# Attention prologue of a four-part layer: transposes on TensorE, slots of two tiles, query weights head by head

### What does this kernel compute?

```python
# x: (8, 4096, 1024) float32, one sequence per core
x = x + attn_a(layernorm(x), proj_q, proj_k, proj_v, proj_o)
x = x + ffn(layernorm(x), w_gate, w_up, w_down)
x = x + attn_b(layernorm(x), Wk, bk, Wv, bv, ln_g, ln_b, Wo, bo)   # quaternion memory
x = x + ffn(layernorm(x), w_gate, w_up, w_down)

def attn_a(x, proj_q, proj_k, proj_v, proj_o):    # 8 query heads of 128, one K and one V of 128
    Q = einsum('bnd,hdk->bhnk', x, proj_q)
    K = einsum('bmd,dk->bmk', x, proj_k)
    V = einsum('bmd,dv->bmv', x, proj_v)
    O = einsum('bhnm,bmv->bhnv', softmax(einsum('bhnk,bmk->bhnm', Q, K)), V)
    return einsum('bhnv,hdv->bnd', O, proj_o)
```

### What does the change do?

The DMA transposes are gone. The prologue runs in 19 slots of two tiles (`u`): TensorE transposes each tile in eight 128x128 pieces against an identity into bf16 views of one PSUM tile (`psT`, in the banks of `psL[1]`), ScalarE copies the even tile to `xT` and VectorE the odd one. Statistics' inverse roots and means are taken for two tiles in one instruction. K is projected in the odd slots, V in two halves; ScalarE now copies K, V and Q out of PSUM. One query head is projected in each of the slots 7 to 14, and its weights are loaded by a DMA of their own, which GpSimd issues in slots 3 to 10, in place of one transfer of all the weights at the start. The attention steps and everything behind them are as before.

```diff
+SLOTS = 19
+QHEADS = {u: (u - 7,) for u in range(7, 15)}
...
+                psT = [psL[1][:, i * 512:(i + 1) * 512].bitcast(BF16) for i in range(2)]
...
                     for t in range(NXB - 1):
                         xload(t)
-                    for t in range(NT):
-                        if t + NXB - 1 < NT:
-                            xload(t + NXB - 1)
-                        E.wait_ge(ap_ok, t + 1)
-                        E.dma_start_transpose(out=xt_out(t), in_=xn[t % 3][:, :]).then_inc(
-                            tl.count(t, t % 3), 16)
+                    for t in range(NXB - 1, NT):
+                        xload(t)
...
+                    heads = 0
+                    for u in range(3, SLOTS):
+                        for h in QHEADS.get(u - 1, ()):
+                            qsquare(h, (u - 2) // 2)
+                            heads += 1
+                        if u % 2:
+                            ksquare((u - 3) // 2, heads)
+                        if u < 11:
+                            E.wait_ge(ap_ok, 2 * u - 2)
+                            if u >= 5:
+                                pql.wait(E, u - 5)
+                            h = slice((u - 3) * 1024, (u - 2) * 1024)
+                            E.dma_start(pq_sb[:, h], dpq[:, h]).then_inc(pql.count(u - 3, u % 2), 16)
...
+                    for u in range(SLOTS):
+                        if 1 <= u <= 16:
+                            negmean(u - 1)
+                        if u < 16:
+                            stats(2 * u)
+                            stats(2 * u + 1)
+                        if 1 <= u <= 16:
+                            E.wait_ge(tr_ok, 2 * u)
+                            E.tensor_copy(xt_out(2 * u - 1), psT[1]).then_inc(xTd_ok, 1)
+                        for h in QHEADS.get(u - 1, ()):
+                            qnorm(h, psS)
+                        if u >= 4 and u % 2 == 0:
+                            knorm((u - 4) // 2)
...
+                    def apply(t):
+                        E.wait_ge(nmr_ok, t // 2 + 1)
                         if t >= 3:
+                            E.wait_ge(tr_ok, t - 2)
                         E.activation(xn[t % 3][:, :], xb[t % NXB][:, :], AF.Identity, bias=nmr[:, t:t + 1],
                                      scale=rstd[:, t:t + 1]).then_inc(ap_ok, 1)
+
+                    def istd(u):
+                        E.wait_ge(mv_ok, 2 * u + 2)
+                        E.activation(rstd[:, 2 * u:2 * u + 2], mv[:, 4 * u + 1:4 * u + 4:2], AF.Ln, bias=ceps[:, :],
+                                     scale=1.0).then_inc(lnx_ok, 1)
+                        E.wait_ge(lnx_ok, u + 1)
+                        E.activation(rstd[:, 2 * u:2 * u + 2], rstd[:, 2 * u:2 * u + 2], AF.Exp, bias=0.0,
+                                     scale=-0.5).then_inc(rstd_ok, 1)
+
+                    for u in range(SLOTS):
+                        if 1 <= u <= 16:
+                            apply(2 * u - 2)
+                            apply(2 * u - 1)
+                        for h in QHEADS.get(u - 1, ()):
+                            qout(h)
+                        if 1 <= u <= 16:
+                            E.wait_ge(tr_ok, 2 * u - 1)
+                            E.activation(xt_out(2 * u - 2), psT[0], AF.Identity, bias=0.0, scale=1.0).then_inc(xTa_ok, 1)
+                        if u < 16:
+                            istd(u)
+                        if u >= 3 and u % 2:
+                            kout((u - 3) // 2)
+                        if u >= 4 and u % 2 == 0:
+                            vout((u - 4) // 2)
 
...
+                    def turn(t):
+                        E.wait_ge(ap_ok, t + 1)
+                        if t >= 2:
+                            E.wait_ge(xTd_ok if t % 2 else xTa_ok, t // 2)
                         for c in range(8):
+                            i = E.transpose(psT[t % 2][:, c * 128:(c + 1) * 128], xn[t % 3][:, c * 128:(c + 1) * 128],
+                                            ident[:, :])
+                        i.then_inc(tr_ok, 1)
+
+                    def kproj(b):
+                        E.wait_ge(xTa_ok, 2 * b + 2)
+                        E.wait_ge(xTd_ok, 2 * b + 2)
+                        if b:
+                            E.wait_ge(k_ok, b)
+                        for c in range(8):
+                            i = E.matmul(psL[0][:, 0:512], pk_sb[:, c * 128:(c + 1) * 128],
                                          xT[:, c * S + b * 512:c * S + b * 512 + 512],
                                          start=(c == 0), stop=(c == 7))
                         i.then_inc(kps_ok, 1)
+
+                    def vproj(b, tts):
+                        if b:
+                            E.wait_ge(v_ok, b)
+                        for tt in tts:
                             t = 4 * b + tt
                             for c in range(8):
+                                i = E.matmul(psL[0][:, 512 + tt * 128:512 + tt * 128 + 128],
                                              xT[:, c * S + t * 128:c * S + t * 128 + 128],
                                              pv_sb[:, c * 128:(c + 1) * 128],
                                              start=(tt == 0 and c == 0), stop=(tt == 3 and c == 7),
                                              skip_group_check=True)
+                        if tts[-1] == 3:
+                            i.then_inc(vps_ok, 1)
+
+                    E.wait_ge(const_ok, CONSTS)
+                    for u in range(1, SLOTS):
+                        odd = u >= 3 and u % 2
+                        even = u >= 4 and u % 2 == 0
+                        b = (u - 3) // 2
+                        if u <= 16:
+                            turn(2 * u - 2)
+                        if u == 3:
+                            E.wait_ge(pkv_ok, 32)
+                        if odd:
+                            kproj(b)
+                        if even:
+                            vproj(b, (2, 3))
+                            knorm(b)
+                        if u <= 16:
+                            turn(2 * u - 1)
+                        for h in QHEADS.get(u - 1, ()):
+                            if h:
+                                E.wait_ge(qn_ok, h)
+                            qnorm(h, psS)
+                        if odd:
+                            vproj(b, (0, 1))
+                        for h in QHEADS.get(u, ()):
+                            pql.wait(E, h)
+                            if h >= 2:
+                                E.wait_ge(q_ok, h - 1)
+                            qproj(h, psO[h % 2], range(8))
                     E.wait_ge(k_ok, NQ)
                     E.wait_ge(v_ok, NQ)
```

More of the change, by code:

```diff
@@ L127, in stage_a @@
                 ones2d = TA("ones2d", [128, 128], BF16)
+                ident = TA("ident", [128, 128], BF16)
                 kmax = TA("kmax", [128, NQ], F32)
@@ L141, in stage_a @@
                 pkv_ok = sem("a_pkv")
-                pq_ok = sem("a_pq")
+                pql = Slots([sem(f"a_pq{i}") for i in range(2)])
                 po_ok = sem("a_po")
@@ L145, in stage_a @@
                 xs = Slots([sem(f"a_xs{i}") for i in range(NXB)])
-                tl = Slots([sem(f"a_tr{i}") for i in range(3)])
+                tr_ok = sem("a_tr")
+                xTa_ok = sem("a_xTa")
+                xTd_ok = sem("a_xTd")
                 bn_ok = sem("a_bn")
@@ L180, in stage_a @@
                 res_ok = sem("a_res")
-                CONSTS = 5
+                CONSTS = 7
                 def xt_out(t):
@@ L221, in gpsimd @@
                     E.memset(ones2d[:, :], 1.0).then_inc(const_ok, 1)
-                    E.dma_start(pq_sb[:, :], dpq[:, :]).then_inc(pq_ok, 16)
                     E.memset(ones_col[:, :], 1.0).then_inc(const_ok, 1)
                     E.memset(triu[:, :], 0.0).then_inc(const_ok, 1)
-                    E.wait_ge(const_ok, 4)
+                    E.memset(ident[:, :], 1.0).then_inc(const_ok, 1)
+                    E.wait_ge(const_ok, 5)
+                    E.affine_select(out=ident[:, :], in_=ident[:, :], compare_op=ALU.is_equal, fill=0.0,
+                                    base=0, pattern=[[-1, 128]], channel_multiplier=1).then_inc(const_ok, 1)
                     E.affine_select(out=triu[:, :], in_=triu[:, :], compare_op=ALU.is_gt, fill=1.0,
@@ L228, in gpsimd, with ksquare @@
                     E.iota(posi[:, :], pattern=[[128, NT]], base=1, channel_multiplier=1).then_inc(pos_ok, 1)
-                    def ksquare(b):
+                    def ksquare(b, heads):
                         E.wait_ge(k_ok, b + 1)
@@ L233, in ksquare, with qsquare @@
                             E.wait_ge(kn_ps, b)
-                        if b >= 3:
-                            E.wait_ge(qn_ps, b - 2)
+                        if heads:
+                            E.wait_ge(qn_ps, heads)
                         E.tensor_tensor(sq[:, :], K_fm[:, b * 512:(b + 1) * 512],
```

(47 more changed lines are left out.)

### What did one profiled run look like?

The page is one execution under the profiler, slowest core; times in us unless marked ns, Lnnn a source line. Parts: engine busy times, 40 slices in busy tenths (PEclk is TensorE's granted clock), DMA queues, the critical chain, the costliest instruction groups (busy, mean ns, idle before and its releaser), DMA issues.

```text
span 3895.6 us, 58252 instructions; the slowest of 8 cores (3866.0 to 3895.6 us)
## 1 busy us (share of the span) xinstructions
PE 3730.2 (96%) x18104; PEld 1622.2 (42%) x18104; DVE 1957.2 (50%) x2886; ACT 1691.8 (43%) x1873; POOL 1145.0 (29%) x1353
## 2 busy tenths in 40 slices
PE   3799999999999987999999999999999999999999
PEld 1333444444444333444444444444444444444444
DVE  4356666666666652222222224565656555565541
ACT  4488888888888852111121121222312131222220
POOL 0366666666666641111111111100101010110111
PEclk8689999999999998999999999999999999999999
DMA  9422233322010116887787666756767675656685
GB/s 224 106 28 34 39 66 58 47 55 50 12 39 12 39 59 196 245 222 212 222 232 227 201 191 186 184 173 168 204 166 225 185 200 177 178 179 170 198 217 155
DMA packets 328553, 563.23 MB, mean 145 GB/s; under 512 B 186816, under 2 KB 186816, under 8 KB 325696
## 3 DMA queue, kind: packets, MB, share of 16 engines
q0 software_dynamic: 90176, 332.97, 32.3%
q1 hardware_dynamic: 238080, 226.54, 21.7%
HBM read 480.78 MB, written 85.98 MB: 145 GB/s over the span
## 4 chain that ended last, share of the span: by engine, by line
PE 59%; DMA 2%; DVE 1%; issue 0%; ACT 0%; SPq 0%; DVEq 0%; ACTq 0%; POOLq 0%
PE psG L1205 17%; PE psU L1205 17%; PE psU L1225 7%; PE psG L1225 7%; PE psX L1257 6%; PE psX L1244 3%; PE psX L1274 1%; DMA lnT<-xn 0%; DMA xb<-x2s 0%; DMA wr<-wgu 0%; PE psX L1284 0%; PE psX L1277 0%; DMA xb<-x1s 0%; DMA x2s<-xr 0%; DVE keys L1009 0%
## 5 line engine op out<-in xcount | busy, mean ns | idle before, releaser
L514 ACT ACTIVATE PT<-psL,negc 128x1024 bf16<-128x1024 f32 x745 | 807.7, 1113 | 107.8 <-PE psL L587 103.8
L1205 PE MATMUL psG<-lnT,wr 128*128 128x512 bf16 x3072 | 729.1, 380 | 44.8 <-DMA lnT<-xn 32.2
L1205 PE MATMUL psU<-lnT,wr 128*128 128x512 bf16 x3072 | 727.7, 380 | 0.0
L1051 DVE SCALAR_TENSOR_TENSOR hact<-psU,gb 128x512 bf16<-128x512 f32 x384 | 265.3, 691 | 787.0 <-ACT gb L1154 787.0
L914 POOL DMA_DIRECT2D wr<-wgu x384 | 202.8, 528 | 1537.3 <-PE psU L1205 920.8
L1154 ACT ACTIVATE gb<-psG 128x512 bf16<-128x512 f32 x384 | 229.4, 597 | 972.3 <-PE psU L1205 972.0
L587 PE MATMUL psL<-Q_all,K_fm 128*128 128x512 bf16 x2048 | 619.8, 385 | 16.7 <-ACT PT L514 13.3
L274 POOL TENSOR_TENSOR xa<-xa,PT 128x512 f32<-128x512 f32 x420 | 484.7, 1154 | 85.0 <-ACT PT L514 36.7
L1205 PEld LDWEIGHTS psG<-lnT,wr 128*128 128x128 bf16 x3072 | 299.9, 98 | 413.0 <-issue 56.7
L1205 PEld LDWEIGHTS psU<-lnT,wr 128*128 128x128 bf16 x3072 | 301.3, 98 | 364.5 <-issue 3.8
L602 PE MATMUL psO<-PT,Vt 128*128 128x512 bf16 x1490 | 450.4, 384 | 0.0
(11 more groups left out here) (164 smaller groups left out, 4023.5 us busy)
## 6 DMA issues: line engine op xcount, KB each, us to landing
wr<-wgu POOLq DMA_DIRECT2D x384, 512.0 KB, 5.3
wr<-wd POOLq DMA_DIRECT2D x192, 512.0 KB, 4.9
xa<-x SPq DMA_DIRECT2D x64, 512.0 KB, 7.0
xb<-x2s SPq DMA_DIRECT2D x64, 512.0 KB, 10.3
x1s<-xa SPq DMA_DIRECT2D x32, 512.0 KB, 4.0
xb<-x1s SPq DMA_DIRECT2D x32, 512.0 KB, 12.6
xr<-x1s SPq DMA_DIRECT2D x64, 256.0 KB, 10.4
x2s<-xr SPq DMA_DIRECT2D x64, 256.0 KB, 6.3
```

The source lines that it names most:

```text
L514: E.activation(PT[e % NPT][:, :], psL[e % 2][:, :], AF.Exp, bias=negc[b % 2][:, :], scale=1.0).then_inc(exp_ok, 1)
L1051: E.scalar_tensor_tensor(hact[:, hc * 512:(hc + 1) * 512], psU[k % 2][:, :], S127, gb[k % 2][:, :], ALU.mult, ALU.mult).then_inc(h_ok, 1)
L1205: i = E.matmul(ps[:, :], wr[m % NWR][:, o + c * 128:o + c * 128 + 128], lnT[:, c * 512:(c + 1) * 512], start=(c == 0), stop=(c == 7))
```

### How long did it take before?

| | |
|---|---|
| median of 2 runs | 3971.05 us (3892.45 to 4049.66) |
| the profiled execution's own time | 3897.18 us |
| its span, slowest core (core 7) | 3895.6 us; the others 3866.0 to 3889.1 us |
| TensorE busy in the span | 3730.2 us, 96% |
| VectorE, ScalarE, GpSimd busy | 1957.2, 1691.8, 1145.0 us |
| mean granted TensorE clock, core 7 (all cores) | 0.977 (0.977 to 0.986 of full speed) |
| TensorE busy tenths, first of 40 slices (97.4 us each) | 3, then 7, then 9 |
| DMA busy tenths and rate in the first slice | 9, at 224 GB/s |
| x tile load, issue to landing | 7.0 us median of 64 on that tile name |
| transpose, issue to landing | 5.3 us median of 32 |

### What happened to the run time?

Faster: a run takes 1.6% less time than it did.

The changed kernel takes 3834.2 to 3838.0 us in its undisturbed runs, against 3892.5 to 3906.0 us for the kernel before in the same comparison: a ratio of 0.984, with a 95% interval of 0.9824 to 0.9856.

The account below looks back on a forecast made before the run. The prologue's tile-to-tile chain was taken as the bound: seventeen slots at 7.3 us (124 us) plus about 10 us put first logits near 134 us instead of 158.7, 25 us off 3897 us; predicted 3872 us, between 3842 and 3898 us.

Parts of the forecast that it names:

- the chain from tile to tile through the DMA transpose: Prologue before: x tile, statistics, normalisation, DMA transpose, then K set the pace; TensorE waits 72.9 us for transposed tiles.
- The order inside a slot: Prologue slot: normalise 1.24, transposes 1.2, K 3.4 or half of V 1.2, VectorE's copy and reductions 2.4 us, next mean.
- the 10 us ahead of the first transpose: Start of the prologue: about 10 us before the first transpose, added to the slots' 124 us.
- The length of a slot: Prologue slots of two tiles: about 8.2 us odd, 6 to 6.5 us even; seventeen at 7.3 us are 124 us.
- near 9 us: Prologue slot where a query head, 2.3 us, and its norm fill TensorE: near 9 us long.
- The eight K matmuls: K projection in an odd prologue slot: 27.4/8 = 3.4 us on TensorE.
- A query head: Query projection in a prologue slot: 18.7/8 = 2.3 us on TensorE.
- VectorE's PSUM copy: Transposed tile's 1024-wide copy out of PSUM in each slot: twice 0.69 us on VectorE.
- The clock: TensorE ahead of and in early attention: 0.65, then 0.81 before; could add or take some, no size given.
- The strongest way to a slower kernel: Slots in lockstep at 9.5 us, logits at 172 us, 0.81 stretch another 100 us, about 19 us: ends near 3925 us.

### Why was the prediction right in kind and short in size?

The main cause of the gain is that attention starts 39 us sooner: the first logits moved from 158.9 to 119.6 us on average over the cores. A kernel that keeps the slots of two tiles and the copies of K and Q on ScalarE, but has the DMA transposes, the query heads and the single transfer of the weights as before, had them at 146.6 us. So moving the transposes to TensorE, placing the query heads in the slots and loading their weights one by one carry 27.0 us together, and the slots with the copies on ScalarE carry 12.3 us. Another 5.5 us or so lie inside attention on every core, and some 15 us, on the slowest core, are a stretch at a clock of 0.81 that the kernel before has in most of its runs and the changed one in none.

*What bounds the prologue.* The forecast named the chain from tile to tile through the DMA transpose. Right: with the DMA transposes put back alone, and the loads of x behind them in the same queue, the kernel took 3858.5 to 3859.9 us instead of 3834.2 to 3838.0 us, with the DMA engines full at a share of 1.02 to 1.09 against 0.66 to 0.72.

*The order inside a slot.* The forecast said that neither ScalarE nor VectorE fills a slot and that the order normalise, transpose, K, copy, next mean does. Right, and the 10 us ahead of the first transpose were too (10.8 us).

*The length of a slot.* This is the step that failed: "about 8.2 us in an odd slot and 6 to 6.5 us in an even one, and near 9 us" with a query head, summed up as 7.3 us each. Slots 8 to 15, all but the last with a query head, took 6.2 us (odd) and 6.6 to 6.7 us (even) on every core, and on core 2 the 15 slots from the first normalisation to the last pair took 98.4 us, 6.6 us each with all waits. Three terms were too large.

- The eight K matmuls were taken at 3.4 us, a mean of 428 ns apart. They took 1.89 us in an odd slot at a granted clock of 1.00 (2.4 GHz), and 2.6 us as the mean of all eight blocks (21.1/8), since the first three, ahead of 56 us, still took some 3.4 us each (10.1 us for the three). The kernel before had the same block at 3.57 us where the clock was 0.50 (1.2 GHz), in its stretch from 120 to 125 us:

```profile
121.56 3.57 PE L544 MATMUL psL<-xT,pk_sb 128*128 128x512 bf16 x8 [4.72 <-DMA xT<-xna]
```

- A query head was taken at 2.3 us and took 1.9 us (15.1/8). The "near 9 us" of a slot with a head did not come about, and the sum left it out: eight of the slots hold a head, and with 9 us for them the forecast's own terms give about 137 us for seventeen slots and not 124 us, which puts the logits near 147 us. So the forecast time is nearer to the measured one than its terms are, and that was luck.
- VectorE's PSUM copy was taken at twice a 512-wide one, 1.38 us, and took 0.69 us. The Trainium skill, "VectorE: DVE Perf Modes", section "The perf-mode tier table", allows a tensor copy with a PSUM operand up to twice the rate; the trace agrees, with 1024 bf16 elements in 690 ns, what 512 f32 elements took before (692 ns).

The forecast put the first logits at 134 us, and they came at 116.7 to 122.0 us.

*What was not split.* The forecast gave no price to the place of the weights or to the query heads behind the last block. With the weights loaded at once at the start the kernel took 3847.6 to 3849.9 us, some 12 us more, through one wait of 12.2 us for the fourth tile of x. With the query heads placed as before it took 3855.3 to 3858.4 us, and the time from the last tile to the first logits was 20.3 us in place of 10.6 us.

*The clock.* The forecast said that the clock could add or take some, that TensorE might reach attention warm or be held lower for longer, and gave it no term in the sum. It gave 20.1 us: attention took 1264.2 us from first to last logits on the slowest core before and 1244.1 us after. Cores of the kernel before that never had the 0.81 stretch took 1248.5 to 1249.1 us, all cores of the changed one 1242.7 to 1244.1 us. Of these 5.5 us, about 2.3 us lie in the first steps, which the kernel before ran at a clock of 0.50 to 0.62 (160 to 165 us): counted from the first logits, the 25th exponential started after 31.1 to 31.7 us there and after 28.6 to 30.1 us in the changed kernel. The rest is spread over the steps behind, where both had 1.00, and its cause is open. With the waits ahead of attention filled it did not go away either (1248.5 to 1249.6 us).

The other 15 us are the stretch itself. The traces show it in the kernel before, also with its waits filled, and in none of the changed kernel and its four variants that keep the slots. By their times, 19 of 28 undisturbed runs of the kernel before have it (3889 us or more, where the others end at 3881 to 3887 us), and the 16 of the slot kernels never, as they spread by at most 4 us within one kernel. The mean clocks of single cores say the same: of 18 of these runs, the nine at 3889 us or more have one pair of neighbouring cores (0 and 1, or 2 and 3) at 0.977 to 0.981 and all others at 0.984 or more, and in the nine shorter ones no core is below 0.983. What in the slots keeps the stretch away is open. A cold TensorE right ahead of attention is not what sets it off: it shows already inside the prologue, at 102 us on core 2 and at 116 us on core 7 of the kernel before, and with the last waits filled two cores had it from 86 us on. Idle time earlier in the prologue was not tested. Long bursts of K, V and query matmuls are hardly it alone: with V in two halves the kernel before still took 3894.6 us and more in all seven undisturbed runs, though no trace shows the stretch in one of those runs. Whether it is the copies of K and Q on ScalarE, the one PSUM buffer for K and V or the timing of the cores against each other was not tried.

*The strongest way to a slower kernel*, slots in lockstep at 9.5 us and a longer stretch at 0.81, did not come about in either half. Its own terms (13 us later and 19 us) add up to 3929 us, not 3925.

### What carries over to other kernels?

Price a matmul that moves to a busier place at the clock that this place will have, not at the mean of the place it leaves: with most of TensorE's waits closed the clock was 1.00 between 60 and 100 us, and the same eight K matmuls took 1.89 us in place of 3.57 us. A large transfer that nobody needs for 50 us does not belong ahead of the first tiles; here its price (10 us of later logits) showed once the DMA engines were otherwise not full, and no longer showed in the last tile with the DMA transposes back as well. And undo the parts of a joined change together as well as one at a time: 17, 16 and 10 us apart were 27 us together.

### What did the runs show of the hardware?

The 0.81 level is a state with a long hold, and pairs of cores share it. On core 2 of the kernel before it first shows near 102 us (0.81 from 102 to 103 us), gives way to a lower level around TensorE's waits, and is there again in each next burst. The columns are the stretch, its length, busy us of PE, PEld, DVE, ACT and POOL, granted clock, DMA share and GB/s.

```profile
112.00:116.00 4.00, 3.08 (x20) 1.42 (x17) 1.07 (x2) 0.00 (x0) 0.84 (x2) 0.81 1.01 248
116.00:128.00 12.00, 6.19 (x35) 3.50 (x36) 7.98 (x19) 6.99 (x13) 1.89 (x2) 0.55 0.39 75
128.00:134.00 6.00, 3.40 (x20) 1.41 (x17) 1.44 (x4) 1.72 (x2) 1.11 (x2) 0.81 0.24 31
```

On cores 6 and 7 it shows by 116 us and ends between 274 and 276 us, on cores 2 and 3 it ends between 260 and 262 us, while TensorE stays fully busy on either side of that moment. So it starts some 43 to 57 us ahead of the first logits, where it is first noticed as a slow attention. The Trainium skill, "TensorE: Matmul & The Clock Gate", section "Seeing it yourself", tells of a peak-current limiter that takes a whole die to 13/16 of the clock, 0.8125, once three of its cores run dense matmuls, and holds it while the load lasts. The level agrees (0.81). The rest does not here: it was on cores 2, 3, 6 and 7, two of each die, it ended under full load, and from 140 to 220 us core 2 of the changed kernel ran attention at 1.00 with TensorE busy for 39.9 of each 40 us.
